# Causal attention scores in a fused attention and expert kernel: four row tiles under one exponential, split first-pass maxima, and small work moved between engines

## The chip, the cores and the metric

One core of one Trainium2 chip. The metric is the device time in microseconds of one execution; the lower the better. Everything below comes from one profiled execution of the kernel before and from its three timed runs.

## The reference, cut to what matters

The input x is 2 x 1024 tokens of 128 numbers. It is normalized to `xn`, and three things are summed: x, a gated recurrence over the tokens of `xn` (a scan, then a layer norm), and a block of attention and experts. The part that the change touches is the attention:

```python
q = _rope(split(c @ wq), pos); k = _rope(split(c @ wk), pos); v = split(c @ wv)  # 16 heads of 4 numbers
scores = jnp.einsum('bhqd,bhkd->bhqk', q, k) / jnp.sqrt(jnp.float32(HD))
scores = jnp.where(causal, scores, -jnp.inf)
attn = jax.nn.softmax(scores, axis=-1)
o = jnp.einsum('bhqk,bhkd->bhqd', attn, v).transpose(0, 2, 1, 3).reshape(b, s, L)
x = x + o @ w_up
```

It is followed by a router (softmax over 8 experts, the best two kept) and by the experts, each `silu(t @ w1) * (t @ w3) @ w2` with 256 hidden numbers. All of it is float32.

## The kernel before, in words

The 2048 tokens are four **chunks** of 512 (chunks 0 and 1 are the first sequence, 2 and 3 the second), and each chunk is four token tiles of 128. The 16 heads are four groups of four. A **unit** is one chunk and one head group, so there are 16 units, 0 to 15, in order (units 0 to 3 are chunk 0, and so on). A query chunk looks at its own keys and, in odd chunks, at those of the chunk before: a unit of an even chunk has 4 key tiles, one of an odd chunk has 8. I call them even and odd units.

To keep float32 precision on bf16 matmuls, q and k are cut in bf16 parts that sit side by side in 32 rows per head; `qkT` and `kpad` hold them transposed. `kpad` has 128 rows for each head, of which only the 32 rows of that head are not zero. The cuts are made at event `split`: those of k (L465 to L476) on GpSimd for chunks 1 to 3, those of q (L709 to L721) on VectorE.

Each unit has two passes.

- **First pass, "fills"** (TensorE L939 to L961, VectorE L734 to L744). For every query tile t and head j, the scores against all keys go to one of two PSUM buffers `s1`, 1024 columns each, with a mask added on the last 128 columns through the matmul of L959; VectorE reduces them to the negated row maximum `negm`. An even unit has 6 fills of 512 to 1024 columns, an odd unit 16 fills of 640 to 1024 columns. GpSimd (event `m`, L490 to L506) then puts the maximum, in three bf16 parts, next to q in `qst`, and TensorE transposes that to `q2T` (event `q2T`), which ScalarE copies out. The fills of unit u+1 run during the steps of unit u.
- **Second pass, "steps"** (TensorE L972 to L986, ScalarE L601 to L609). For every key tile kt, the scores are computed transposed, maximum already subtracted, one head of 512 query columns at a time (narrower for the causal tiles), in one of two `s2` buffers of 512 columns. ScalarE takes the exponential to `P`. For the four causal key tiles GpSimd zeroes the upper triangle (L511 to L516). Then event `pv` (L987 to L1004) multiplies P by v for the four heads, as four tiles of 32 array columns, and adds up in `pv`. `P` has two buffers, one per key tile. At the end of a unit event `pvout` copies `pv` to `pvs` (VectorE, L748), event `oT` transposes and divides it (L1010, L755, L758).

Between the units come, for the next chunk, `ln`, `xn`, `xT`, `qkv`, `split`, `qkT`, `kpad` (normalize, project, cut, transpose, pad by DMA), and for the chunk just done `oTT`, `up`, `rms2`, `tT`, `router`, `gate` (the output projection, a norm, the router). After the last unit comes the expert stage, 64 steps of `moe_h`, `moe_silu`, `moe_hid`, `moe_y`, with the recurrence and the output between them. It needs `t_hi` and `t_lo`, the two float32r parts of the tokens made at event `router`.

Each engine executes its instructions in the order of one list, `SCHEDULE`, made by `plan()` (L90 to L168): every event gets a planned time, worked out from constants (`UNIT_US`, `LEAD`, `PROLOGUE_AT`, `POST_AT`, ...), and the events are sorted by it. The same list serves all engines, and each picks its part; the real times come from the semaphores alone. Each queue is strictly in order: a TensorE instruction that waits holds back all behind it.

```python
                    if f >= 2:
                        pe.wait_ge(s1_free, f - 1)        # fill: its buffer must be reduced
                    if s >= 2:
                        pe.wait_ge(exp_done, s - 1)       # step: its buffer must be read
                    if heads[0] == 0 and quad >= 2:
                        act.wait_ge(pv_done, quad - 1)    # exponential: its half of P must be free
```

## Time and profile before

| what | value |
| --- | --- |
| median of 3 timed runs | 524.76 us (524.64 to 525.9) |
| the profiled execution's own time | 523.57 us |
| its span, first to last instruction | 521.7 us |
| TensorE busy / VectorE / ScalarE / GpSimd | 86% / 64% / 50% / 42% of the span |
| before unit 0 (0 to 48.7 us) | projections, cuts and first fills of chunk 0, constants |
| units 0 to 15 (48.7 to 349.1 us) | attention, with the prologues and routers of the chunks between |
| after unit 15 (349.1 us to the end) | experts, recurrence, output |

The unit borders are the ends of ScalarE's copies of `q2T`, one per unit. A busy TensorE is not one at its peak, since the ends of matmuls are modelled; idle time of an engine costs something only where others wait for it.

### The profile page before, as it was taken

What the parts mean: (1) busy time and instruction counts of PE and PEld (TensorE: products, weight loads), DVE (VectorE), ACT (ScalarE), POOL (GpSimd) and SP (SyncE); (2) the same over time, 40 slices, a digit from 0 to 9 for tenths busy, and PEclk for the clock granted to TensorE, in tenths of its full rate; (3) what the DMA queues carried; (4) which work ended last, traced back from release to release, by engine and by line L of the source; (5) the groups of instructions that cost most, each with busy time, mean ns of one, the idle gap of its engine ahead of it and who ended that gap; (6) DMA issues with size and microseconds to landing.
All of it is one profiled execution on the core that took longest, in us unless ns stands there. A gap on an engine that the chain in (4) does not pass through costs nothing.

```text
span 521.7 us, 7531 instructions
## 1 busy us (share of the span) xinstructions
PE 451.0 (86%) x2725; PEld 236.7 (45%) x2758; DVE 334.0 (64%) x569; ACT 259.9 (50%) x458; POOL 220.0 (42%) x292
## 2 busy tenths in 40 slices
PE   3465997998889889987899899889998998998996
PEld 2343543434343334553334343235565665665563
DVE  2857679896958675679997877014683653553463
ACT  2112765675576657753577567763623423423421
POOL 6513353357420422352203122036475485476464
PEclk9978999999999999999999999999999999999999
DMA  3062100000001000100004000031004003000000
GB/s 97 0 200 104 41 3 0 1 1 1 1 1 42 0 3 0 43 2 0 3 1 162 1 1 1 3 119 43 0 1 182 1 0 162 21 1 0 21 0 20
DMA packets 9155, 16.75 MB, mean 32 GB/s; under 512 B 1504, under 2 KB 8352, under 8 KB 8352
## 3 DMA queue, kind: packets, MB, share of 16 engines
q1 hardware_dynamic: 8016, 16.06, 9.1%
q8 instruction: 22, 0.36, 0.3%
q10 hardware_dynamic: 1104, 0.22, 0.2%
q14 instruction: 13, 0.11, 0.1%
HBM read 13.06 MB, written 1.11 MB: 27 GB/s over the span
## 4 chain that ended last, share of the span: by engine, by line
PE 64%; DVE 16%; ACT 10%; issue 4%; POOL 3%; DMA 1%; SPq 0%; ACTq 0%; POOLq 0%; DVEq 0%
PE pv L1001 12%; PE s L983 9%; PE pv L1075 9%; DVE negm L743 8%; ACT P L607 6%; PE s L1063 5%; PE s L1065 5%; PE s L1064 5%; PE s L957 5%; PE s L954 3%; ACT qkT L581 2%; PE s L959 2%; PE misc L1010 1%; PE misc L925 1%; PE misc L1081 1%
## 5 line engine op out<-in xcount | busy, mean ns | idle before, releaser
L607 ACT ACTIVATE P<-s 128x512 f32<-128x512 f32 (+1 forms) x304 | 165.9, 574 | 94.0 <-PE s L983 91.0
L743 DVE TENSOR_REDUCE negm<-s 128x1 f32<-128x640 f32 (+6 forms) x176 | 176.8, 1026 | 50.4 <-PE s L959 48.9
L541 POOL TENSOR_TENSOR gated_sb<-silu_sb,gate_all 128x512 f32<-128x512 f32 x64 | 84.5, 1324 | 60.9 <-ACT silu_sb L632 49.0
L983 PE MATMUL s<-q2T,kpad_words 128*128 128x512 bf16 (+3 forms) x367 | 101.7, 326 | 6.7 <-ACT P L607 4.2
L515 POOL TENSOR_SCALAR_AFFINE_SELECT P<-P 128x512 f32<-128x512 f32 x64 | 41.2, 645 | 145.1 <-ACT P L607 145.1
L1001 PE MATMUL pv<-P,vaug 128*32 128x512 f32 (+3 forms) x768 | 81.8, 498 | 4.5 <-POOL P L515 3.9
L632 ACT ACTIVATE silu_sb<-s 128x512 f32<-128x512 f32 x64 | 38.2, 599 | 92.0 <-PE s L1065 91.5
L957 PE MATMUL s<-kpad_words,qkT 128*128 128x128 bf16 (+3 forms) x254 | 69.7, 308 | 6.9 <-DVE negm L743 5.1
L1063 PE MATMUL s<-t_hi,w_hi 128*128 128x512 f32 x128 | 73.0, 571 | 0.0
L1075 PE MATMUL pv<-hid,w_sb 128*128 128x512 f32 x128 | 66.9, 605 | 7.0 <-ACT pvs L638 4.1
L983 PEld LDWEIGHTS s<-q2T,kpad_words 128*128 128x128 bf16 x384 | 32.5, 98 | 72.5 <-ACT P L607 59.4
L848 DVE TENSOR_TENSOR hid<-gated_sb,s 128x512 f32<-128x512 f32 x64 | 42.8, 681 | 34.6 <-POOL gated_sb L541 34.6
L959 PE MATMUL s<-msk,idh 128*128 128x128 bf16 x256 | 54.1, 225 | 1.1 <-DVE negm L743 1.0
L1065 PE MATMUL s<-t_hi,w_lo 128*128 128x512 f32 x128 | 50.5, 395 | 0.0
L954 PE MATMUL s<-kpad_words,qkT 128*128 128x512 bf16 x114 | 43.6, 382 | 7.8 <-DVE negm L743 6.8
L1064 PE MATMUL s<-t_lo,w_hi 128*128 128x512 f32 x128 | 50.0, 391 | 0.0
L957 PEld LDWEIGHTS s<-kpad_words,qkT 128*128 128x128 bf16 x256 | 25.8, 101 | 23.3 <-issue 8.4
L959 PEld LDWEIGHTS s<-msk,idh 128*128 128x128 bf16 x256 | 25.9, 101 | 18.0 <-issue 0.9
L1075 PEld LDWEIGHTS pv<-hid,w_sb 128*128 128x128 f32 x128 | 22.4, 188 | 21.1 <-DVE hid L848 9.1
L1064 PEld LDWEIGHTS s<-t_lo,w_hi 128*128 128x128 f32 x128 | 24.2, 189 | 15.9 <-issue 12.9
L1063 PEld LDWEIGHTS s<-t_hi,w_hi 128*128 128x128 f32 x128 | 24.1, 188 | 15.8 <-issue 13.0
L748 DVE COPY pvs<-pv 128x512 f32<-128x512 f32 x16 | 11.0, 685 | 24.8 <-PE pv L1001 24.8
(164 smaller groups left out, 462.1 us busy)
## 6 DMA issues: line engine op xcount, KB each, us to landing
gate_all<-gate_rows SPq DMA_DIRECT2D x4, 2048.0 KB, 7.3
kpad_words<-qkT SPq DMA_DIRECT2D x16, 128.0 KB, 2.5
kpad_words<-in_w SPq DMA_DIRECT2D x1, 2048.0 KB, 7.7
xin<-in_x SPq DMA_DIRECT2D x4, 256.0 KB, 4.6
w_sb<-in_w SPq DMA_DIRECT2D x1, 1024.0 KB, 9.6
out<-rec SPq DMA_DIRECT2D x2, 256.0 KB, 2.3
out<-A SPq DMA_DIRECT2D x2, 256.0 KB, 2.4
W_sb<-in_W SPq DMA_DIRECT2D x1, 128.0 KB, 9.4
```

Source lines behind the costliest of these rows:

```text
L541: pool.tensor_tensor(gated_sb[:, e % 2], silu_sb[:, e % 2], gate_all[:, n % 2, k // 2, :], ALU.mult)\
L607: act.activation(P[:, quad % 2, heads[0]:heads[-1] + 1, 0:w], s2[s % 2][:, 0:w * len(heads)].rearrange("p (j q) -> p j q", q=w), ACT.Exp, ...
L743: dve.tensor_reduce(negm[:, u % 2, t, heads[0]:heads[-1] + 1], src, axis=AX.X, op=ALU.max, negate=True).then_inc(s1_free, 1)
L954: pe.matmul(s1[f % 2][:, base:base + CHUNK], q, kpad[KPART[n - 1]][:, GH * g + j, :], start=True, stop=True)
L957: pe.matmul(s1[f % 2][:, base:base + own], q, kpad[KPART[n]][:, GH * g + j, 0:own], start=True, stop=False)
L959: last = pe.matmul(s1[f % 2][:, base + own - 128:base + own], idh[:, :], msk[:, :], start=False, stop=True)
L983: last = pe.matmul(s2[s % 2][:, w * i:w * (i + 1)], part[:, GH * g + j, 128 * (kt % TILES):128 * (kt % TILES + 1)], q2T[:, u % 2, CHUNK - ...
L1001: last = pe.matmul(pv[32 * j:32 * (j + 1), CHUNK - w:CHUNK], vaug[:, TILES * (n - n % 2) + kt, col:col + 32], P[:, quad % 2, j, 0:w], star ...
L1063: pe.matmul(dst, w_hi[:, c], t_hi[:, n, :], start=True, stop=False)
L1064: pe.matmul(dst, w_hi[:, c], t_lo[:, n, :], start=False, stop=False)
L1065: pe.matmul(dst, w_lo[:, c], t_hi[:, n, :], start=False, stop=True).then_inc(full, 1)
L1075: pe.matmul(pv[:, :], w2_sb[:, k, :], hid[:, s % HID_BUFS], start=(k == 0), stop=(k == STEPS_MOE - 1)).then_inc(y_done, 1)
```

## The change

- **Steps.** One step per key tile. `s2` becomes one buffer of four PSUM banks. The four heads' matmuls take only the 32 rows of their head, from `kpad` and from `q2T`, so they are four row tiles of the array that write four banks; one exponential of up to 2048 columns per partition reads all four. Each step now waits for the exponential of the step before. Event `pv` is planned right behind the next step for the unmasked key tiles (`PV_LAG` 0.01), half a step behind for the masked ones.
- **Fills.** `s1` becomes two buffers of 512 columns. In odd units the scores against the earlier chunk (piece 0, 16 fills of 512 columns) and against the own chunk (piece 1, 11 fills of 384 or 512 columns) are reduced apart, and VectorE takes the smaller of the two negated maxima (`m_joined`). An even unit has the 11 fills of piece 1 alone.
- **Moved from VectorE to ScalarE:** `pvout`, and the copy that makes `t_hi`. **Moved from VectorE to GpSimd:** `xn` and the cuts of q for chunks 1 to 3, the multiplication at event `tT`, and the subtraction that makes `t_lo`.
- The expert stage's three buffer pairs are cut from the new `s1` and `s2`; one of its steps instead of two is planned before the last unit's end (`EARLY`). Plan constants change with it.

```diff
-EARLY = 2
+EARLY = 1
...
-UNIT_US = [10.21, 22.65, 9.69, 21.25]
+UNIT_US = [10.0, 20.5, 9.7, 20.0]
...
-EARLY_AT = [8.55, 4.0]
+EARLY_AT = [4.0]
...
-PV_LAG = 0.38
-FILL_COST = 373.9
-STEP_COST = 3000.0
+PV_LAG = 0.01
+PV_LAG_MASKED = 0.5
+FILL_COST = 150.0
+STEP_COST = 1000.0
...
-        s1 = [ctx.enter_context(nc.psum_tensor(f"s1_{i}", [128, 1024], fp32)) for i in range(2)]
-        s2 = [ctx.enter_context(nc.psum_tensor(f"s2_{i}", [128, CHUNK], fp32)) for i in range(2)]
+        s1 = [ctx.enter_context(nc.psum_tensor(f"s1_{i}", [128, CHUNK], fp32)) for i in range(2)]
+        s2 = ctx.enter_context(nc.psum_tensor("s2", [128, GH, CHUNK], fp32))
...
-        h1 = [s1[0][:, 0:CHUNK], s1[1][:, 0:CHUNK], s2[0][:, :]]
-        h3 = [s1[0][:, CHUNK:2 * CHUNK], s1[1][:, CHUNK:2 * CHUNK], s2[1][:, :]]
+        h1 = [s1[0][:, :], s2[:, 0, :], s2[:, 2, :]]
+        h3 = [s1[1][:, :], s2[:, 1, :], s2[:, 3, :]]
...
+                elif event == "xn" and at[0]:
+
+                    n, = at
+                    pool.wait_ge(norm_steps, 6 * n + 6)
...
+                        pool.tensor_tensor(a, a, r, ALU.add).then_inc(qsplit_steps, 1)
+                        pool.memset(q[:, :, 6, :], 0.0).then_inc(qsplit_steps, 1)
...
+                elif event == "tT":
+                    n, = at
+                    pool.wait_ge(rms_steps, 4 * n + 4)
+                    pool.tensor_tensor(x2[:, :, :], x2[:, :, :], rs[:, n, 2][:, :, None].broadcast_to([128, TILES, D]),
+                                       ALU.mult).then_inc(t4_done, 1)
...
+                    act.wait_ge(s2_full, quad + 1)
+                    if quad >= 2:
                         act.wait_ge(pv_done, quad - 1)
...
+                    act.activation(P[:, quad % 2, :, 0:w], s2[:, :, 0:w], ACT.Exp, scale=0.5).then_inc(exp_done, 1)
+                elif event == "pvout":
+                    u, = at
+                    act.wait_ge(pv_done, QUADS_TO[u])
...
+                elif event == "m" and UNITS[at[0]][0] % 2:
+
                     u, = at
-                    dve.wait_ge(pv_done, QUADS_TO[u])
-                    dve.tensor_copy(pvs[:, :], pv[:, :]).then_inc(pv_evac, 1)
+                    dve.wait_ge(s1_free, FILLS_TO[u])
+                    dve.tensor_tensor(negm[:, u % 2, 1], negm[:, u % 2, 1], negm[:, u % 2, 0], ALU.min)\
+                        .then_inc(m_joined, 1)
...
+                        if piece == 0:
+                            last = pe.matmul(s1[f % 2][:, :], q, kpad[KPART[n - 1]][:, GH * g + j, :],
+                                             start=True, stop=True)
...
-                    if s >= 2:
-                        pe.wait_ge(exp_done, s - 1)
+                    if quad:
+                        pe.wait_ge(exp_done, quad)
                     part = kpad[KPART[n - n % 2 + kt // TILES]]
-                    for i, j in enumerate(heads):
-                        last = pe.matmul(s2[s % 2][:, w * i:w * (i + 1)],
-                                         part[:, GH * g + j, 128 * (kt % TILES):128 * (kt % TILES + 1)],
-                                         q2T[:, u % 2, CHUNK - w:CHUNK], start=True, stop=True)
+                    for j in range(GH):
+                        rows = slice(32 * j, 32 * j + 32)
+                        last = pe.matmul(s2[:, j, 0:w],
+                                         part[rows, GH * g + j, 128 * (kt % TILES):128 * (kt % TILES + 1)],
+                                         q2T[rows, u % 2, CHUNK - w:CHUNK], start=True, stop=True)
```

## Rows read from the trace of the kernel before

**Rows 1.** The page, part 1: busy time by engine.

```profile
PE 451.0 (86%) x2725; PEld 236.7 (45%) x2758; DVE 334.0 (64%) x569; ACT 259.9 (50%) x458; POOL 220.0 (42%) x292
```

**Rows 2.** Windows of seven units and the sum: us, busy us per engine, clock, DMA.

```profile
59.90:70.10 10.20, 9.54 (x91) 4.96 (x90) 7.10 (x9) 6.60 (x13) 4.77 (x10) 1.00 0.02 5
...
81.00:95.60 14.60, 12.06 (x91) 5.22 (x92) 12.97 (x15) 7.21 (x13) 5.28 (x11) 1.00 0.00 1
...
118.60:153.20 34.60, 28.72 (x208) 13.76 (x215) 26.78 (x49) 20.20 (x37) 16.95 (x22) 1.00 0.00 1
...
177.80:203.20 25.40, 22.39 (x162) 9.55 (x161) 16.03 (x30) 15.75 (x31) 7.51 (x13) 1.00 0.01 1
...
256.80:278.70 21.90, 21.46 (x159) 8.40 (x153) 19.01 (x29) 15.68 (x31) 3.50 (x8) 1.00 0.07 18
...
304.40:325.60 21.20, 20.30 (x146) 7.49 (x140) 16.16 (x27) 15.31 (x30) 3.56 (x8) 1.00 0.00 1
325.60:349.10 23.50, 19.81 (x135) 6.97 (x133) 1.18 (x3) 16.91 (x32) 3.82 (x6) 1.00 0.05 13
sum 300.40, PE 267.89 PEld 120.06 DVE 216.97 ACT 193.42 POOL 94.02; mean PE 16.74 PEld 7.50 DVE 13.56 ACT 12.09 POOL 5.88
```

**Rows 3.** Timeline of unit 15: start, us, engine, line, operation, idle before.

```profile
331.24 1.06 PE L1001 MATMUL pv<-P,vaug 128*32 128x512 f32 x8
...
334.29 1.06 PE L1001 MATMUL pv<-P,vaug 128*32 128x512 f32 x8
...
335.28 0.60 PE L983 MATMUL s<-q2T,kpad_words 128*128 128x512 bf16 x2
335.71 1.08 ACT L607 ACTIVATE P<-s 128x512 f32<-128x512 f32 x2 [0.72 <-PE s L983]
...
336.36 0.39 PE L983 MATMUL s<-q2T,kpad_words 128*128 128x512 bf16 x1 [0.47 <-ACT P L607]
```

**Rows 4.** Groups by form, ScalarE: count, busy us, mean ns, idle before.

```profile
L607 ACT ACTIVATE P<-s 128x512 f32<-128x512 f32 x240 | 136.0, 596 | 74.9 <-PE s L983 72.3 <-remote 0.4
...
L607 ACT ACTIVATE P<-s 128x384 f32<-128x384 f32 x64 | 30.0, 491 | 19.2 <-PE s L983 18.7
```

**Rows 5.** Timeline of unit 12: TensorE's changes of tile shape, two reductions.

```profile
266.28 2.08 DVE L743 TENSOR_REDUCE negm<-s 128x1 f32<-128x896 f32 x2
...
266.62 0.38 PE L983 MATMUL s<-q2T,kpad_words 128*128 128x512 bf16 x1
...
266.93 1.06 PE L1001 MATMUL pv<-P,vaug 128*32 128x512 f32 x8
...
267.93 0.39 PE L983 MATMUL s<-q2T,kpad_words 128*128 128x512 bf16 x1
...
268.15 0.38 PE L954 MATMUL s<-kpad_words,qkT 128*128 128x512 bf16 x1
```

**Rows 6.** Groups by form, TensorE: count, busy us, mean ns of one record.

```profile
L1001 PE MATMUL pv<-P,vaug 128*32 128x384 f32 x128 | 13.6, 497 | 2.0 <-POOL P L515 1.4 <-ACT P L607 0.5
```

**Rows 7.** Groups by form, VectorE.

```profile
L743 DVE TENSOR_REDUCE negm<-s 128x1 f32<-128x896 f32 x32 | 34.0, 1085 | 3.3 <-PE s L959 3.0
...
L748 DVE COPY pvs<-pv 128x512 f32<-128x512 f32 x16 | 11.0, 685 | 24.8 <-PE pv L1001 24.8
...
L743 DVE TENSOR_REDUCE negm<-s 128x4 f32<-128x512 f32 x8 | 5.5, 690 | 2.8 <-PE s L959 2.1 <-POOL qst L500 0.6
```

**Rows 8.** Timeline of GpSimd before the first unit.

```profile
38.16 0.72 POOL L468 TENSOR_TENSOR A<-A 128x256 f32<-128x256 f32 x1 [10.62 <-DVE vaug L702]
...
41.55 0.98 POOL L476 TENSOR_TENSOR kst<-A,kst 128x256 bf16<-128x256 f32 x1
45.60 0.26 POOL L500 CAST qst<-negm 128x16 bf16<-128x16 f32 x1 [3.07 <-DVE negm L743]
```

**Rows 9.** Timeline of GpSimd in unit 7.

```profile
191.73 0.73 POOL L468 TENSOR_TENSOR A<-A 128x256 f32<-128x256 f32 x1 [11.23 <-DVE vaug L702]
...
198.58 0.64 POOL L515 TENSOR_SCALAR_AFFINE_SELECT P<-P 128x512 f32<-128x512 f32 x1 [2.56 <-ACT P L607]
```

More of the change, by code:

```diff
@@ L126, in plan @@
         add(start[u] - Q2T_AHEAD, "q2T", u)
-        spread = shares([STEP_COST + w * len(heads) for _, heads, w in steps])
-        for k, (kt, heads, w) in enumerate(steps):
+        spread = shares([STEP_COST + w * GH for _, w in steps])
+        for kt, w in steps:
             us = UNIT_US[n]
-            add(start[u] + us * spread[k], "step", u, k, kt, heads, w)
-            if heads[0] == 0 and (kt or u):
-                lag = [j for j, s in enumerate(steps) if s[0] == kt][-1]
-                after = start[u] + us * (spread[lag] + PV_LAG / len(steps))
+            add(start[u] + us * spread[kt], "step", u, kt, w)
+            if kt or u:
+                lag = PV_LAG_MASKED if kt > TILES * (n % 2) or not kt else PV_LAG
+                after = start[u] + us * (spread[kt] + lag / len(steps))
                 add(after, "pv", u if kt else u - 1,
@@ L191 @@
 FILLS_TO = [sum(len(fills_of(n)) for n, _ in UNITS[:u + 1]) for u in range(len(UNITS))]
-STEPS_TO = [sum(len(steps_of(n)) for n, _ in UNITS[:u + 1]) for u in range(len(UNITS))]
 QUADS_TO = [sum(len_kt(v) for v in range(u + 1)) for u in range(len(UNITS))]
+JOINED_TO = [sum(n % 2 for n, _ in UNITS[:u + 1]) for u in range(len(UNITS))]
 MASKS_TO = [TILES * (u + 1) for u in range(len(UNITS))]
@@ L495, in _ @@
                     dst = maxima[:, :, GH * g:GH * (g + 1), :]
+                    own, M = negm[:, u % 2, 1], 4 * u
                     pool.wait_ge(s1_free, FILLS_TO[u])
```

138 lines of the change are left out of this document (74 added, 64 removed).

## The prediction

> **What bounds the kernel now.** I first read the page: TensorE is busy 451.0 of 521.7 us, no other engine over 334 [rows 1]. Then I cut the trace at the unit borders. The 16 units take 300.4 us; TensorE is busy 267.9 of them, VectorE 217.0, ScalarE 193.4 [rows 2]. The reader should see three kinds of unit there. In units that run odd steps beside odd fills, TensorE is full (21.46 of 21.90, 20.30 of 21.20). In unit 3, even steps beside odd fills, VectorE is the busiest (12.97 of 14.60). Unit 15 has no fills left: VectorE works 1.18 us, TensorE has slack, and yet it lasts 23.50, more than unit 14 with all its fills. There the loop step, exponential, step sets the time. The timeline of unit 15 shows it: one key tile takes 334.29 - 331.24 = 3.05 us from `pv` to `pv`, and ScalarE stands idle 0.7 us between two runs of exponentials since the next step comes late [rows 3]. The clock is at full speed (2.4 GHz, shown as 1.00) in all these windows.
>
> **A step and its exponential.** Exponentials take 596 ns for 512 columns and 491 for 384 [rows 4], so 0.82 ns a column and 0.18 us fixed. One of 2048 columns is 0.596 + 1536 x 0.00082 = 1.86 us; the four of a key tile are 2.38 us now, less what overlaps. The widths 1536, 1024, 512 give 1.44, 1.02, 0.60. The new wait makes a chain: an exponential that starts at 335.71 ends at 336.31, the next step starts 0.05 later (336.36), and the exponential of a step that starts at 335.28 starts 0.43 later [rows 3]. So a turnaround is 0.48 us if the row tiles run together, and a full key tile 1.86 + 0.48 = 2.34 us against 3.05. No row shows row tiles. The nearest one is `pv`: four column tiles in two passes each, eight records of 512 columns in 1.06 us, where eight in line at 0.22 would be 1.76 [rows 5], so those tiles overlap. I take full overlap (four steps' matmuls in the time of one, spaced 0.22 now [rows 5]); the other bound is none, 3 x 0.22 = 0.66 more per key tile. The Trainium skill, "TensorE: Matmul & The Clock Gate", Part 3, has a measured 3.07 times for four row tiles of 512 columns, which would add under 0.1 us; no run here shows it yet.
>
> Per odd unit TensorE is spared 19.5 matmuls of 512 columns (three quarters of 13312 columns), at 0.22 per 512: 4.3 us; per even unit (5120 columns) 1.6 us.
>
> **Changes of tile shape.** A step 0.31 us ahead of `pv` is 0.09 later than the usual 0.22; from the start of `pv` to that of the next step it is 1.00 us [rows 5], of which 0.84 is its own streaming (16 groups of 384 columns are busy 13.6 us [rows 6], 0.85 each, so 0.21 us per 128 columns), so 0.16. Each of 96 steps is now a shape of its own between fills and `pv`: one or two more changes, about 0.12 each, 12 to 23 us of TensorE against 8 x 4.3 + 8 x 1.6 = 47 spared. The Trainium skill, "TensorEngine Tiling (Array Packing)", Key Properties, says that a change of tiling mode drains TensorE: it speaks against the change. By it each change would cost the tail of the matmul ahead, 0.38 - 0.22 = 0.16 us, 31 us for two changes per step; the rows show 0.09 and 0.16, so the trace agrees in kind.
>
> I use 0.12 in the walks below.
>
> **The fills** keep their columns, but come in buffers of 512: 27 in place of 16 in an odd unit, 11 in place of 6 in an even one. A reduction of 896 columns takes 1085 ns, one of 512 takes 690 [rows 7], and two in line overlap 2 x 1.085 - 2.08 = 0.09 us [rows 5]: each in line costs 0.60 for 512. An odd unit's are 27 x 0.60 = 16.2 us instead of 16 x (0.163 + 832 x 0.00103 - 0.09) = 14.9. More important, VectorE now has at most two buffers, 1.2 us of work, when TensorE turns to a step and `pv`, where it had 1.9.
>
> I walk one unmasked key tile of an odd unit with four fills behind `pv`. Step at 0; `pv` at 0.34; first fill at 1.31, its reduction 1.74 to 2.43; second fill at 1.53, reduced until 3.03; third fill 2.49; fourth 3.09; next step 3.33. The exponential has been over since 2.29, so it isn't the bound: two reductions, a fill, step and `pv` are a ring of 3.33 us, with VectorE idle 0.9 of it. Five such tiles, then 2.1, 1.9 and 1.6 for the narrow ones: 22.3 us, against 21.9 and 21.2 measured for units 12 and 14 [rows 2]. The lower bound is the chain of exponentials, 5 x 2.34 + 1.92 + 1.50 + 1.08 + 1.2 for two copies = 17.4. I take 21.6, no change, since backlogs cover part of the idle 0.9, and the walk is nearest. That holds for six units. Of them unit 5 is 34.60 long with VectorE 26.78 busy [rows 2]: cuts of q (bounded by GpSimd's 4.4 us for those of k [rows 8]), the 1 us multiplication, `pvout` leave VectorE; I take -3.0 there, -1.5 for the others together: **-4.5**.
>
> - Six even units beside even fills: `pv` is planned behind two fills there, so VectorE stays fed. Tiles of 2.4, 2.0, 1.9, 1.6 and 1.1 us of copies make 9.0 against 10.20 in the shortest [rows 2]: **-7.2**.
> - Units 3 and 11: the fills bound them, 16.2 - 14.9 = +1.3 of reductions, -0.69 for the copy [rows 7], +0.6 each: **+1.2**.
> - Unit 7, odd steps beside even fills (25.40 [rows 2]): spared 4.3 of TensorE, of which the queue below takes a little: **-4.0**.
> - Unit 15: tiles 5 x 2.34 + 0.4 (one expert step) + 1.92 + 1.50 + 1.03, a tail of 1.3 and 0.7 of head: 18.6 against 23.50: **-4.9**.
> - One expert step of six matmuls moves behind the last unit: **+1.4**. ScalarE now does `pvout` ahead of its table load and first `silu`, beside VectorE before: 0 to 1.9, I take **+1.0**, since two expert steps cover part.
>
> **GpSimd's queue.** Before unit 0, cuts of k run from 38.16 to 42.53, and event `m` starts at 45.60, when the fills are in [rows 8]. The seven instructions for q, of the same kinds, follow now: 5.2 us (4.4 to 6.9), so `m` starts at 47.7: **+2.1**, and `q2T` and all units with it. `xn` of chunk 1 moves up to a microsecond, hidden by fills. In unit 7 the cuts of k start at 191.73, end 4.4 later, and a triangle follows at 198.58 [rows 9]; with q's it comes at 201.3. `pv` waits for it, TensorE and the next step behind: 0 to 2.7, I take **+1.0**. In unit 5 GpSimd has a gap there of the same size: nothing. In the expert stage it gets the multiplication and subtraction of chunk 3: **+0.5**.
>
> **Sum:** -4.5 - 7.2 + 1.2 - 4.0 - 4.9 + 1.4 + 1.0 + 2.1 + 1.0 + 0.5 = -13.4 us. The profiled execution took 523.57 (span 521.7), giving 510.2; the median, 524.76, is 1.2 above, so 511 in a measurement.
>
> **Rivals.**
> - *The fills come free of the ring.* For: the plan puts other work and the narrow tiles between, and VectorE would need only 17 of 21.6 us. Then the six odd units near 19 us each: -2.6 x 6 = -16, 495.
> - *The gains are eaten.* Even units keep their length, since there copies, `q2T` and the boundary bind (+7), and both GpSimd terms reach their upper ends (+3): 521, with a tail into no change.
> - *Slower: the two short `s1` buffers become the bound.* Place: TensorE's queue, where a fill waits for `s1_free` ahead of the next step. For: the walk gives 3.33 us against 3.05 in unit 15 and VectorE idle in each ring. If unmasked key tiles take 3.7 rather than 3.33, odd units are 24.2, +2.6 x 6 = +16, even ones gain nothing (+7): 534. It decides the sign when the ring costs 13.4 / 48 = 0.28 us more per key tile than in my sum. Against: TensorE was full before and is spared 47 us.
> - *The change doesn't do what it says:* the row tiles run one after the other. Then 0.66 per key tile on the chains, 96 x 0.66 = 63 less some that is hidden: about 560.
>
> **Numbers.** Forecast 0.55 (502 to 518), free fills 0.20, gains eaten 0.12 (of which 0.05 within 0.3%, about what a measurement of this kernel can tell from no change), short buffers 0.10, serial tiles 0.03. Faster: 0.55 + 0.20 + 0.07 = 0.82; same 0.05; slower 0.13. The range takes in half of the free fills' case and ends short of the two slower ones: 496 to 524.
>
> **What would show it.** One exponential of 1.86 us per full key tile, 96 in all; row-tile matmuls that start within 0.1 us of each other; unit 15 at 18 to 19 us with 2.34 per tile; odd units with fills at 21 to 22, TensorE's idle there put down to `negm`; even ones near 9; `m` of unit 0 after 47 us. Wrong: row tiles 0.2 us apart, odd units over 23.5 or under 20, or a granted clock below full speed in unit 15, where TensorE now idles most.

## The result, and the profile after

The changed kernel takes 550.65 us (median of 4 runs, 547.0 to 554.4) against 524.7 for the kernel before: ratio 1.049, 95% interval 1.040 to 1.058. It is slower by 26 us, where 511 was forecast and the range ended at 524. Its profiled execution took 553.4 us with a span of 551.7, exactly 30.0 more than the span of before; the sums below are made against these spans.

From the page of the changed kernel, the busy time by engine (against [rows 1]), and the granted clock in 40 slices of the span:

```profile
PE 436.6 (79%) x2730; PEld 215.4 (39%) x2758; DVE 314.4 (57%) x644; ACT 245.3 (44%) x270; POOL 247.0 (45%) x333
...
PEclk9768999997899989796999999999999999999999
```

TensorE, VectorE and ScalarE all work less than before, and the kernel is longer: what grew is idle time, and some of TensorE's work ran at half clock. The windows of the changed kernel, cut at the starts of the copies of `q2T` (units 0, 1, 3, 5, 7, 8, 9, 10, 12, 14, 15 and the sum of all 16; columns as in [rows 2]):

```profile
51.72:64.91 13.19, 11.13 (x102) 5.88 (x102) 6.89 (x11) 9.11 (x9) 2.86 (x7) 0.78 0.16 33
64.91:73.78 8.87, 8.61 (x89) 3.69 (x90) 6.93 (x13) 6.41 (x9) 4.64 (x9) 1.00 0.06 13
...
84.50:100.16 15.66, 12.13 (x90) 4.24 (x92) 13.98 (x26) 7.16 (x9) 6.52 (x11) 1.00 0.00 1
...
126.82:163.90 37.08, 28.61 (x189) 11.65 (x190) 21.80 (x47) 16.22 (x16) 21.94 (x30) 0.87 0.00 0
...
192.69:216.06 23.37, 19.78 (x160) 7.50 (x157) 11.79 (x31) 14.30 (x13) 9.53 (x18) 0.93 0.01 2
216.06:233.50 17.44, 11.25 (x93) 4.54 (x90) 7.55 (x14) 6.41 (x7) 10.99 (x21) 0.80 0.00 1
233.50:250.78 17.28, 11.99 (x130) 6.75 (x130) 8.18 (x15) 10.39 (x13) 6.21 (x11) 1.00 0.15 31
250.78:270.81 20.03, 15.74 (x103) 7.12 (x105) 11.76 (x23) 7.36 (x11) 6.33 (x12) 0.74 0.01 1
...
285.42:308.54 23.12, 18.83 (x151) 5.91 (x152) 18.58 (x39) 13.09 (x11) 3.41 (x8) 1.00 0.01 2
...
332.98:356.00 23.02, 17.24 (x142) 5.26 (x140) 17.60 (x38) 13.44 (x11) 3.35 (x8) 1.00 0.00 1
356.00:378.54 22.54, 15.27 (x138) 5.87 (x135) 0.48 (x2) 16.18 (x15) 3.23 (x6) 1.00 0.14 57
sum 326.82, PE 253.18 PEld 99.80 DVE 205.21 ACT 178.92 POOL 112.61; mean PE 15.82 PEld 6.24 DVE 12.83 ACT 11.18 POOL 7.04
```

Units 8, 9 and 10 of the kernel before, cut in the same way (not among the rows of the prediction):

```profile
203.24:216.04 12.80, 11.41 (x127) 6.70 (x120) 7.46 (x10) 9.76 (x17) 3.50 (x8) 1.00 0.17 38
216.04:226.74 10.70, 10.24 (x99) 6.06 (x92) 8.46 (x12) 6.77 (x14) 6.14 (x11) 1.00 0.03 7
226.74:242.01 15.27, 12.43 (x106) 6.62 (x112) 12.47 (x21) 7.23 (x15) 5.05 (x11) 1.00 0.01 2
```

Unit by unit the 30.0 us are: +3.7 before unit 0; units 0 to 2 together -0.2; units 8 to 10 +16.0; the six odd units with fills of odd units (4 to 6, 12 to 14) +12.2, of which +10.3 in chunk 1 and +1.9 in chunk 3; units 3 and 11 +0.8; unit 7 -2.0; unit 15 -1.0; the expert stage +0.6. So the ring of the clean chunk 3 is nearly what was walked, and most of the loss is in chunks 1 and 2, where prologues and post stages stand among the units. Of the 16.0 us of units 8 to 10, TensorE's idle time makes 11.1 and its busy time 4.9, though it has fewer matmuls to do there: part of that work ran at half clock.

Four places in the timeline of the changed kernel (start, us, engine, line, operation, idle before): ahead of unit 0, in unit 8, in unit 14 and in unit 15.

```profile
27.20 3.13 POOL L471 TENSOR_SCALAR xn<-xin,mv,sc 128x128 f32<-128x128 f32 x4
30.39 1.12 PE L957 MATMUL misc<-idf,xn 128*128 128x128 f32 x4 [4.09 <-POOL xn L471]
...
217.81 0.73 POOL L479 TENSOR_TENSOR A<-A 128x256 f32<-128x256 f32 x1
...
221.66 0.72 POOL L489 TENSOR_TENSOR A<-A 128x256 f32<-128x256 f32 x1
...
225.21 0.72 POOL L499 TENSOR_TENSOR qst<-A,qst 128x256 bf16<-128x256 f32 x1
225.88 1.22 POOL L541 TENSOR_SCALAR_AFFINE_SELECT P<-P 128x512 f32<-128x512 f32 x2
226.62 1.94 PE L1039 MATMUL pv<-P,vaug 128*32 128x512 f32 x8 [5.69 <-issue]
...
229.69 1.02 ACT L643 ACTIVATE P<-s 128x1024 f32<-128x1024 f32 x1 [7.83 <-PE s L1022]
...
337.03 0.40 PE L1022 MATMUL s<-q2T,kpad_words 32*128 32x512 bf16 x4
337.36 1.06 PE L1039 MATMUL pv<-P,vaug 128*32 128x512 f32 x8
337.48 1.88 ACT L643 ACTIVATE P<-s 128x2048 f32<-128x2048 f32 x1 [0.26 <-PE s L1022]
...
338.35 0.60 PE L991 MATMUL s<-kpad_words,qkT 128*128 128x512 bf16 x2
338.78 1.89 DVE L789 TENSOR_REDUCE negm<-s 128x1 f32<-128x512 f32 x3 [0.87 <-PE s L991]
339.53 0.39 PE L991 MATMUL s<-kpad_words,qkT 128*128 128x512 bf16 x1 [0.57 <-DVE negm L789]
340.13 0.39 PE L991 MATMUL s<-kpad_words,qkT 128*128 128x512 bf16 x1 [0.21 <-DVE negm L789]
340.45 0.39 PE L1022 MATMUL s<-q2T,kpad_words 32*128 32x512 bf16 x4
...
359.60 0.39 PE L1022 MATMUL s<-q2T,kpad_words 32*128 32x512 bf16 x4 [1.25 <-ACT P L643]
360.05 1.88 ACT L643 ACTIVATE P<-s 128x2048 f32<-128x2048 f32 x1
...
361.98 0.39 PE L1022 MATMUL s<-q2T,kpad_words 32*128 32x512 bf16 x4 [0.74 <-ACT P L643]
```

What to see. In unit 14 the ring stands as it was walked: from one step to the next it is 340.45 - 337.03 = 3.42 us (3.33 forecast; the tiles around it take 2.63, 3.58 and 3.42), VectorE idle 0.87 in it, TensorE waiting twice for a reduction. In unit 15, without fills, it is 361.98 - 359.60 = 2.38 us (2.34 forecast), and the four row tiles take 0.39 together, as one such matmul did [rows 5]. In unit 8 GpSimd is in the cuts of chunk 3 from 217.81 to 225.93, twelve instructions, with two triangles queued behind; TensorE stands still for 5.69 us (the view names no releaser, but the `pv` that follows is the one that needs the first triangle) and ScalarE for 7.83; by its end the clock is halved (the window from 225.01 below): the eight records of `pv` take 1.94 us, not 1.06.

TensorE's waits in the whole changed kernel (engine, line, who, us in total, times, longest):

```profile
PE s L995 <- DVE negm L789: 15.5, 39, 1.1
PE s L991 <- DVE negm L789: 12.3, 34, 0.7
PE misc L1007 <- POOL qst L532: 10.0, 6, 3.0
```

Before, the first two were 5.1 and 6.8 us. Counted among the units alone they are 25.7 us in 68 waits, against 7.9 in 19 before. Before, no unit had a stretch at half clock (1.2 GHz). After, one reaches about 6 us into unit 0 (mean clock 0.78), and six more stand between it and the expert stage. The two longest and the sum of the six, in windows of the changed kernel:

```profile
225.01:231.84 6.83, 5.22 (x30) 2.33 (x34) 1.90 (x5) 1.02 (x1) 3.60 (x9) 0.51 0.00 0
252.31:262.56 10.25, 8.90 (x52) 4.36 (x54) 4.07 (x8) 4.05 (x5) 2.57 (x3) 0.51 0.00 1
sum 34.14, PE 30.26 PEld 12.99 DVE 12.67 ACT 14.48 POOL 12.80; mean PE 5.04 PEld 2.16 DVE 2.11 ACT 2.41 POOL 2.13
```

30.3 us of TensorE's work at half clock would have taken 15.1 at full clock. So these six cost at most 15 us, the one in unit 0 (4.9 us of work) at most 2.5, and all of them less where TensorE would have waited anyway.

### The profile page after: what moved, and what is told of

It reads as the page before. It is cut to its first block, busy times and chain, and to the rows that moved or that the text cites. A ratio compares the mean times of both kernels' runs of the same rounds, so it can differ in the third digit from the quotient of the medians.

```text
span 551.7 us, 7487 instructions
## 1 busy us (share of the span) xinstructions
PE 436.6 (79%) x2730; PEld 215.4 (39%) x2758; DVE 314.4 (57%) x644; ACT 245.3 (44%) x270; POOL 247.0 (45%) x333
## 4 chain that ended last, share of the span: by engine, by line
PE 51%; DVE 18%; POOL 11%; issue 9%; ACT 8%; DMA 1%; another core or an unknown queue 1%; ACTq 0%; POOLq 0%; DVEq 0%
DVE negm L789 12%; PE pv L1039 9%; PE pv L1113 9%; ACT P L643 5%; PE s L1103 4%; PE s L1101 4%; PE s L1102 4%; PE s L995 4%; PE s L1022 3%; PE s L991 3%; PE misc L963 2%; POOL P L541 2%; PE s L997 2%; PE misc L1119 1%; POOL gated_sb L577 1%
## 5 line engine op out<-in xcount | busy, mean ns | idle before, releaser
L789 DVE TENSOR_REDUCE negm<-s 128x1 f32<-128x512 f32 (+3 forms) x304 | 189.5, 658 | 86.5 <-PE s L997 58.7
L643 ACT ACTIVATE P<-s 128x2048 f32<-128x2048 f32 (+1 forms) x96 | 139.2, 1450 | 119.7 <-PE s L1022 119.6
L1039 PE MATMUL pv<-P,vaug 128*32 128x512 f32 (+3 forms) x768 | 85.8, 520 | 11.0 <-issue 5.7
L995 PE MATMUL s<-kpad_words,qkT 128*128 128x128 bf16 (+3 forms) x247 | 68.6, 320 | 17.3 <-DVE negm L789 15.5
L995 PEld LDWEIGHTS s<-kpad_words,qkT 128*128 128x128 bf16 x256 | 26.1, 103 | 70.8 <-DVE negm L789 55.8
L997 PE MATMUL s<-msk,idh 128*128 128x128 bf16 x256 | 52.4, 232 | 1.5 <-DVE negm L789 0.7
L991 PE MATMUL s<-kpad_words,qkT 128*128 128x512 bf16 x109 | 40.9, 396 | 14.1 <-DVE negm L789 12.3
L1022 PE MATMUL s<-q2T,kpad_words 32*128 32x512 bf16 (+3 forms) x384 | 34.5, 349 | 7.8 <-ACT P L643 6.1
L1102 PEld LDWEIGHTS s<-t_lo,w_hi 128*128 128x128 f32 x128 | 24.2, 189 | 15.9 <-issue 12.9
L991 PEld LDWEIGHTS s<-kpad_words,qkT 128*128 128x128 bf16 x128 | 11.2, 97 | 48.9 <-DVE negm L789 41.5
L1039 PEld LDWEIGHTS pv<-P,vaug 128*32 128x32 f32 x768 | 15.9, 111 | 34.0 <-issue 30.9
```

Source lines behind the costliest of these rows:

```text
L643: act.activation(P[:, quad % 2, :, 0:w], s2[:, :, 0:w], ACT.Exp, scale=0.5).then_inc(exp_done, 1)
L789: dve.tensor_reduce(negm[:, u % 2, piece, t, heads[0]:heads[-1] + 1], src, axis=AX.X, op=ALU.max, negate=True).then_inc(s1_free, 1)
L991: last = pe.matmul(s1[f % 2][:, :], q, kpad[KPART[n - 1]][:, GH * g + j, :], start=True, stop=True)
L995: pe.matmul(s1[f % 2][:, base:base + own], q, kpad[KPART[n]][:, GH * g + j, 0:own], start=True, stop=False)
L997: last = pe.matmul(s1[f % 2][:, base + own - 128:base + own], idh[:, :], msk[:, :], start=False, stop=True)
L1039: last = pe.matmul(pv[32 * j:32 * (j + 1), CHUNK - w:CHUNK], vaug[:, TILES * (n - n % 2) + kt, col:col + 32], P[:, quad % 2, j, 0:w], star ...
```

## The experiments

The theories: the loss comes from the short `s1` buffers (the prediction's slower rival), from the moves to GpSimd and ScalarE, from the single, long step, or from the constants of the plan. Some kernels take a part out of the changed kernel, the others put one part into the kernel before. Their medians stand against 524.7 to 524.8 for the kernel before on the same chips; a number in square brackets is a 95% interval of the ratio.

**1. The cuts of q back on VectorE** (from the changed kernel):

```diff
 (gpsimd, "split")
-                        S, a, r, q = 7 * n, A1[:, 0], A2[:, 0], qst[:, n % 2]
-                        pool.tensor_tensor(a, a, r, ALU.add).then_inc(qsplit_steps, 1)
...
 (vector, "split")
-                    if n:
-                        continue
```

> The changed kernel with one thing undone: the cuts of q of chunks 1 to 3 are on VectorE again. Theory A (GpSimd's queue: the longer cuts hold back a triangle of P, TensorE stands still behind pv, and its clock then falls): unit 8 goes from 17.4 us to 13, the stall of 5.7 us ahead of pv is gone, half-clock stretches after unit 7 vanish, units 8 to 10 together from 54.7 to about 42, the whole about 532. Theory B (the short fill buffers are what costs, the stall is a detail): only the stall itself comes back, 5 to 6 us, about 545.

Measured: 551.7 us, 1.054 [1.047, 1.060]. **2. All moved small work back** (`xn`, cuts, `tT`'s multiplication, `t_lo`, `t_hi`, `pvout`), each as here:

```diff
 (scalar)
-                elif event == "pvout":
-                    u, = at
-                    act.wait_ge(pv_done, QUADS_TO[u])
...
 (vector)
+                elif event == "pvout":
+                    u, = at
+                    dve.wait_ge(pv_done, QUADS_TO[u])
+                    dve.tensor_copy(pvs[:, :], pv[:, :]).then_inc(pv_evac, 1)
```

> The changed kernel with all moved small work back where it was: xn, cuts of q, the tT multiplication, t_lo, t_hi and pvout on VectorE. The steps, the one exponential and the split fills stay. Theory A: the moves cost all that was lost and more, so the rest is a gain: under 520. Theory B: the steps and fills themselves lose: odd units beside odd fills at 23 or more, the whole between 530 and 545. VectorE gets 37 us of work back, so units 5 and 13 would be longer than in a_qcut.

Measured: 551.8 us, 1.050 [1.045, 1.055]. Neither gives anything back in sum. In 1, unit 8 does shrink from 17.4 to 14.2 us, near the 13 of theory A, with a wait of 3.1 us for a reduction in place of the 5.69; but unit 9 grows from 17.3 to 19.0 and unit 10 stays at 20.0. In 2, unit 0 begins at 49.4 instead of 51.7 and units 4 to 6 take 5.0 us less, but units 8 to 10 stay long (15.8, 17.3, 20.3 us), and units 0, 11, 13 and 15 take 8 us more in all. 44.4 us of TensorE's work in the units of 2 ran at half clock, against 35.2 in the changed kernel (30.3 and 4.9 above), so the clock may hide a gain. In sum the moves aren't the loss inside this kernel; without the clock that isn't shown.

**3. Steps with 128 rows again,** everything else as changed:

```diff
-                                         part[rows, GH * g + j, 128 * (kt % TILES):128 * (kt % TILES + 1)],
-                                         q2T[rows, u % 2, CHUNK - w:CHUNK], start=True, stop=True)
+                                         part[:, GH * g + j, 128 * (kt % TILES):128 * (kt % TILES + 1)],
+                                         q2T[:, u % 2, CHUNK - w:CHUNK], start=True, stop=True)
```

> The changed kernel with steps that use all 128 rows of kpad and q2T again, four matmuls in line, all else the same. If row tiles overlap and their changes of shape are cheap, a step's matmuls go from 0.40 to 1.04 us and the chain of each key tile gets 0.64 longer where it binds: 10 to 40 us slower than the changed kernel. Theory C (changes of tile shape, or an array that is three quarters idle for the clock's gate, are what costs): not slower, and fewer half-clock stretches.

Measured: 577.8 us, 1.100 [1.097, 1.104]. The row tiles save 27 us as long as one score buffer is used. With 14 below, where steps and buffer together are worth nothing, they pay for the single buffer and not for more.

**4. All the moves alone,** put into the kernel before; **5. only `pvout` and `t_hi` on ScalarE,** put into it. The edits are those of the change, word for word; the core of 5:

```diff
-                    dve.tensor_copy(pvs[:, :], pv[:, :]).then_inc(pv_evac, 1)
+                    act.activation(pvs[:, :], pv[:, :], ACT.Copy).then_inc(pv_evac, 1)
-                    dve.tensor_copy(t_hi[:, n, :], tTf[:, :]).then_inc(t_split, 1)
+                    act.activation(t_hi[:, n, :], tTf[:, :], ACT.Copy).then_inc(t_split, 1)
```

> The kernel before with only the moves of small work made (xn, cuts of q, tT, t_lo to GpSimd; pvout, t_hi to ScalarE). Theory A: the same queueing on GpSimd as in the changed kernel: start of unit 0 later by 2 to 4 us, a wait of TensorE behind a triangle in unit 7 or 8: 5 to 15 us slower than before (530 to 540). Theory B: the moves help, since VectorE is relieved: 515 to 522.

> The kernel before with only pvout and t_hi moved to ScalarE. b_moves took 532.6 with GpSimd's share as well. If GpSimd's queue made all of those 8 us, this one is at 523 to 526; if pvout behind the exponentials on ScalarE holds pv back, 528 or more.

Measured: 532.6 us, 1.014 [1.010, 1.019], and 526.5 us, 1.002 [1.000, 1.004]. GpSimd's share thus costs about 6 us where the rest is intact, ScalarE's 0 to 2 (its interval reaches down to no change). In 4, TensorE waits 6.6 us in two waits for `xn` on GpSimd.

**6. `pv` half a stretch behind its step** in the plan, in the changed kernel:

```diff
-PV_LAG = 0.01
+PV_LAG = 0.5
```

> The changed kernel with pv of the unmasked key tiles planned half a step behind the next step instead of right behind it (PV_LAG 0.5), so that two fills come between. Theory B (ring: step and pv back to back let VectorE run dry, 0.9 us per key tile): a full key tile goes from 3.42 and 3.58 us in unit 14 to about 2.9, odd units beside odd fills from 23 to 21, the whole about 535. Theory D (the single exponential is what costs: a step waits for all of it, and ScalarE's copies for TensorE stand behind it): within 5 us of the changed kernel, and units 8 to 10 stay at 54 to 55 us together.

Measured: 544.2 us, 1.038 [1.035, 1.040]: -6.5 us, where theory B wanted about 535. Units 12 and 14 shrink to 21.8 and 20.8 us, as B wanted for odd units; units 8 to 10 stay at 55.8, as D said. The place of `pv` directly behind the step is a part of the loss, in the units with odd steps and fills.

**7. Steps in two halves** of two heads, each with its own banks and an exponential of 1024 columns:

```diff
-                    act.activation(P[:, quad % 2, :, 0:w], s2[:, :, 0:w], ACT.Exp, scale=0.5).then_inc(exp_done, 1)
+                    act.activation(P[:, quad % 2, own, 0:w], s2[:, own, 0:w], ACT.Exp, scale=0.5).then_inc(exp_done, 1)
```

> The changed kernel with each step cut in two halves of two heads: two row tiles, then one exponential of up to 1024 columns, each half waiting for its own two banks alone, pv behind the second half. Theory D: TensorE is ahead by half a step, no turnaround is left on the chain (two exponentials of 1.03 us per full key tile, 1.96 in all, instead of 1.88 + 0.5), copies on ScalarE wait at most 1 us; units 8 to 10 from 55 to 45, unit 15 from 22.5 to 19, the whole 525 to 535. Theory B: the fills' ring is broken too by pv's new place, so it reads like a_lag5; only a difference to a_lag5 speaks for D. Theory A (GpSimd's queue): no change in units 8 and 5.

Measured: 556.6 us, 1.062 [1.056, 1.068]. Two buffers for the scores don't help in this form; the halves also move `pv` behind the second half and the masked ones to 0.2 of a stretch, so it isn't a test of the buffers alone. One row of TensorE's waits of this kernel shows what took over; the longest of the five stands in unit 8 again, where GpSimd is in the cuts until 224.6 us:

```profile
PE pv L1041 <- POOL P L543: 11.8, 5, 6.0
```

**8. The split fills alone,** put into the kernel before: same lists of fills, same joining minimum, two buffers of 512 columns.

```diff
-    if n % 2 == 0:
-        return [(0, [0, 1, 2, 3], 128), (1, [0, 1, 2, 3], 256), (2, [0, 1], 512), (2, [2, 3], 512),
...
+    out = [(t, [j], 0) for t in range(TILES) for j in range(GH)] if n % 2 else []
...
-FILL_COST = 373.9
+FILL_COST = 150.0
```

> The kernel before with only the fills split: pieces of 512 columns at most in the same two buffers, the own and the earlier chunk's maxima joined by a minimum; steps, exponentials and all small work as before. Theory B: VectorE has 1.2 us of work in hand instead of 1.9 and 128 reductions more at 0.06 to 0.1 us: 8 to 20 us slower (533 to 545). Theory D: the split costs only the reductions' own 0.6 us per unit where VectorE binds: 525 to 529.

Measured: 538.4 us, 1.026 [1.024, 1.029]: +13.7 us by this part alone. Is it the depth, or the number of reductions (304 for 176)?

**9. The same fills in four buffers of 512 columns,** in the four banks that the kernel before had for them; **10. the same four buffers, but TensorE only three fills ahead** (the second diff, against 9):

```diff
-                    if f >= 2:
-                        pe.wait_ge(s1_free, f - 1)
+                    if f >= 4:
+                        pe.wait_ge(s1_free, f - 3)
-                    own = 128 * (t + 1)
+                    own, off = 128 * (t + 1), CHUNK * (f % 2)
-                            base = own * i
+                            base = off + own * i
```

```diff
-                    if f >= 4:
-                        pe.wait_ge(s1_free, f - 3)
+                    if f >= 3:
+                        pe.wait_ge(s1_free, f - 2)
```

> The kernel before with the split fills of the change (68 to 96 shorter fills and reductions a pair of groups instead of 32 to 44), but in four 512-column buffers, the same four banks that the kernel before had as two of 1024 columns; TensorE waits for the reduction four fills back instead of two. The same fills in two buffers of 512 columns gave 538.4 us, +13.7. Theory of depth (the half-size ring lets TensorE run only one 512-column reduction ahead, so each delay of either engine is paid): 525 to 530 us. Rival, number (each further reduction and each turn between the engines costs, whatever the depth: more instructions, the joining minimum ahead of m): 535 to 539 us.

> The kernel before with split fills in four 512-column buffers, but TensorE let only three fills ahead instead of four (two ahead: 538.4, four: 520.9, both +-1.5). Theory of depth: most of the 17.5 us comes back with the first step of slack, 523 to 529. Rival (the banks, not the number of fills ahead, are what matters: two kernels that write each bank's two halves in turn): 520 to 522.

Measured: 520.9 us, 0.992 [0.989, 0.995], **0.8% faster than the kernel before,** and 527.2 us, 1.004 [1.002, 1.006]. So the number of reductions isn't the cost; with two, three and four fills ahead the same work takes 538.4, 527.2 and 520.9 us. TensorE's waits for reductions, first with two buffers, then with four:

```profile
PE s L973 <- DVE negm L753: 14.8, 30, 3.6
...
PE s L969 <- DVE negm L753: 6.8, 19, 0.8
```

```profile
PE s L973 <- DVE negm L753: 6.9, 10, 3.7
```

With two buffers it is 21.6 us in 49 waits; with four, 6.9 in 10, and the fills of 512 columns no longer stand among the seven longest.

**11. The plan's prologue times moved with the units** (the changed kernel), since in the shorter plan chunk 3's prologue had slid from the start of unit 8 into it; **12. the plan's `UNIT_US` of before,** in the changed kernel:

```diff
-PROLOGUE_AT = [0.0, -31.68, 50.47, 100.26]
+PROLOGUE_AT = [0.0, -31.68, 48.7, 90.9]
```

```diff
-UNIT_US = [10.0, 20.5, 9.7, 20.0]
+UNIT_US = [10.21, 22.65, 9.69, 21.25]
```

> The changed kernel with one line of the plan changed: PROLOGUE_AT = [0, -31.68, 48.7, 90.9] for [0, -31.68, 50.47, 100.26], so that the last chunk's qkT transposes are planned at the start of unit 8 again (121.9 against a start of 122.0), as the plan before had them (131.3 against 131.4), instead of 9.3 us into it, among the post stage of chunk 1 and on the same misc bank. Theory E (the fixed times of PROLOGUE_AT, left behind by the smaller UNIT_US, are what lengthens units 8 to 10 from 38.8 to 54.7 us): units 8 to 10 come back to 40 to 44 us, the whole to about 539 (536 to 542). Rival F (those units are long because of ScalarE's 1.88-us exponentials in front of its evacuations and of the half-speed clock, wherever the plan puts the prologue): units 8 to 10 stay at 52 to 56 us and the whole within 2 us of the changed kernel's 550.7.

> The changed kernel with UNIT_US = [10.21, 22.65, 9.69, 21.25] of the kernel before, so that every event without a place in a unit (prologues, post stages, the gate's steps, w's pieces) falls on the same step of the same unit as in the plan before. Theory E: units 8 to 10 from 54.7 back to 40 to 44 us and unit 4 to 6 some us shorter as well; whole 533 to 541. Rival F (the order is not the cause): units 8 to 10 stay at 52 to 56, whole 548 to 553.

Measured: 556.4 us, 1.060 [1.054, 1.066], and 549.0 us, 1.046 [1.042, 1.050]. As sums both miss, and E as it was worded falls. By unit they do say something: units 8 and 9 together shrink from 34.7 to 25.6 us in 11 and 26.4 in 12 (23.5 in the kernel before), so the displaced prologue is what lengthened these two. Unit 10 doesn't come back (21.2 and 18.3 us, 15.3 before), so that units 8 to 10 end at 46.8 and 44.7, short of the 40 to 44 that E wanted; and chunk 1 (units 4 to 7) grows from 115.9 to 129.1 and 121.2 us. Why it does was not looked into: in 11 the prologue's load moved into it, in 12 its own order is that of before.

**13. Three edits together** (11, `PV_LAG` 0.5, cuts of q on VectorE); **14. only the new steps and split fills left** (12, `PV_LAG` 0.5, all moves undone). Beside the diffs above, both have

```diff
-PV_LAG = 0.01
+PV_LAG = 0.5
```

> The changed kernel with three edits together: PROLOGUE_AT as in a_at, PV_LAG 0.5 (pv behind the next step's fills; alone it gave -6.5 us), and the cuts of q on VectorE again (alone 0 within 2 us). Theory E and the theory of pv standing right behind its exponential add up: 550.7 - 12 - 6.5 = about 532 (527 to 536). Rival F: only the pv part, 543 to 546.

> The changed kernel with only its score steps (row tiles, one exponential) and its split fills left: UNIT_US of the kernel before, PV_LAG 0.5, and all the moved small work back on VectorE. Against b_fills (538.4 us; the kernel before with the split fills in two short buffers) it differs in the steps alone, beside STEP_COST and EARLY. Theory S (the new steps gain little once the short buffers bind, and lose what a single score buffer and the halved clock cost): 532 to 542 us, units 12 to 15 within 3 us of b_fills' 96.9. Rival P (the plan, pv's place and the moves are the whole of the loss beyond the fills, and the steps gain what was forecast): 520 to 529 us.

Measured: 540.1 us, 1.026 [1.021, 1.032], between the two forecasts; and 540.3 us, 1.031 [1.025, 1.036], theory S. Against 8 (538.4), which it differs from by the steps (and by `PV_LAG`, `STEP_COST` and `EARLY`), 14 is 1.9 us slower, which is inside the noise of the two: **the new steps are worth nothing** in sum. Chunk 3 gains (units 12 to 15 90.6 us, against 96.9 in 8); unit 10 loses (20.3 against 15.9, at a mean clock of 0.66), and unit 0 starts 1.1 later and chunk 1 is 1.7 longer. In unit 10 TensorE is busy 17.64 us against 13.30 in 8, which is all of the 4.4 us that the unit lost, and about 38 us of the units of 14 lie at half clock, against 3.4 in 8:

```profile
235.79:251.66 15.87, 13.30 (x108) 6.50 (x112) 13.29 (x27) 7.32 (x15) 4.55 (x9) 1.00 0.01 2
```

```profile
238.68:258.95 20.27, 17.64 (x105) 7.20 (x105) 14.24 (x27) 6.24 (x8) 4.52 (x10) 0.66 0.00 1
```

So it isn't shown that the steps save nothing at a full clock: what they saved may have gone to the clock. Why the clock falls in unit 10 with these steps and not in 8 stays open.

**15. The changed `UNIT_US` on top of the split fills** (kernel 8), **16. on top of 9, 17. alone in the kernel before:**

```diff
-UNIT_US = [10.21, 22.65, 9.69, 21.25]
+UNIT_US = [10.0, 20.5, 9.7, 20.0]
```

> The kernel before with the split fills in two 512-column buffers (b_fills, 538.4 us) and the change's UNIT_US, which shifts the prologues and post stages by up to 9 us against the units, with the steps and pv as before. Theory of the plan: units 8 to 11 go from 56.0 to over 62 us, whole 544 or more. Rival (the shifted plan costs nothing where ScalarE's work comes in 574-ns pieces and the scores have two buffers, so that the loss in units 8 to 10 comes from the new steps): 537 to 541, units 8 to 11 at 55 to 58.

> The kernel before with split fills in four buffers (520.9 us) and the change's UNIT_US. With two buffers the same edit of the plan cost 12.5 us (538.4 to 550.9). Theory of slack (without a buffer ahead every shift of an event against the fills stops TensorE, with two more ahead it doesn't): 521 to 525 us. Rival (the shifted order costs the same whatever the depth, through misc and GpSimd's splits): 530 to 536.

> The kernel before with the change's UNIT_US and nothing else. Theory of slack (its two 1024-column buffers hold as much as four short ones): 525 to 530 us. Rival (the order costs 12 us by itself, so that this one edit of constants is a part of the change's loss on its own): 534 to 539.

Measured: 550.9 us, 1.048 [1.045, 1.051]; 532.1 us, 1.014 [1.009, 1.018]; 537.8 us, 1.026 [1.023, 1.028]. Four constants cost 12.5, 11.1 and 13.0 us, whatever the buffers. The theory of slack, by which four buffers would hide them, falls. One place where it happens is in the timeline of kernel 17, the kernel before with these constants, in unit 8 (from 203.12):

```profile
204.79 0.41 DVE L711 TENSOR_TENSOR A<-A 128x256 f32<-128x256 f32 x1
...
208.04 0.83 DVE L721 TENSOR_TENSOR qst<-A,qst 128x256 bf16<-128x256 f32 x1
...
208.79 2.34 DVE L743 TENSOR_REDUCE negm<-s 128x2 f32<-128x1024 f32 x2
...
210.14 0.22 PE L957 MATMUL s<-kpad_words,qkT 128*128 128x128 bf16 x1 [2.64 <-DVE negm L743]
...
211.13 0.87 ACT L607 ACTIVATE P<-s 128x384 f32<-128x384 f32 x2 [3.10 <-PE s L983]
```

The plan puts the cuts of chunk 3 at 100.26 + 21 = 121.26. With the old constants unit 8 begins at 4 x 10.21 + 4 x 22.65 = 131.44, so they fall into the middle of unit 7, an odd unit beside few fills (its VectorE is busy 16.03 of 25.40 us [rows 2]; GpSimd's cuts there from 191.73, [rows 9]). With the new ones it begins at 122.0, and in the trace the cuts run inside unit 8, a short unit beside the next unit's fills. The reduction waits behind 4.1 us of cuts, TensorE's next fill for it (2.64 us), the next steps behind the fill, ScalarE for them; and the rest of the prologue now falls into unit 9. The two windows of kernel 17 (the rows of before are above):

```profile
203.12:216.45 13.33, 10.53 (x91) 5.73 (x88) 10.71 (x16) 6.41 (x14) 7.91 (x13) 0.87 0.01 1
216.45:233.75 17.30, 14.38 (x131) 8.89 (x124) 8.64 (x12) 10.70 (x18) 6.64 (x12) 0.90 0.14 31
```

Units 8 and 9 together take 30.6 us instead of 23.5. Of these 7.1 us, 3.9 are more idle time of TensorE (5.7 for 1.8) and 3.3 more busy time, since two stretches of 3.4 us run at half clock there. The same cuts are the 8.1 us of GpSimd in unit 8 of the changed kernel above, with triangles behind them. Which other displaced event makes the remaining 6 us (chunk 3 is longer by 6.0 in kernel 17) wasn't looked for by a run, and stays open. `UNIT_US` also changes the pace at which fills and steps are planned in every unit, so the displaced blocks need not be all of it.

**18. ScalarE's moves** (the diff of 5) **on top of 9:**

> The best version so far (the kernel before with split fills in four 512-column buffers, 520.9 us) with pvout and t_hi on ScalarE as in the change. Alone on the kernel before that was +1.7 (0.0 to +2.1 us). Theory: VectorE is the engine that the shortened fills wait for, so taking 16 copies of 685 ns off it gains 1 to 4 us: 517 to 520. Rival: nothing or a loss as alone: 520 to 524.

Measured: 522.2 us, 0.994 [0.992, 0.996]. No gain over 520.9: taking 16 copies off VectorE gives nothing once there are four buffers. Kernel 9 stays the best.

## Why the prediction was wrong, point by point

Two steps of the prediction failed. It took the odd units' fills as "no change" (21.6 us a unit), and in the kernel before the split fills in short buffers alone cost 13.7 us. And it priced every unit in the order of the trace of before, the even units at -7.2 us together, while the change rewrites the constants that make the order: those constants alone cost 13.0 us in the kernel before, and the even units came out at +15.8.

The parts in their order, each against the line above: split fills in short buffers +13.7 (8); the new steps +1.9 (14 against 8); the changed `UNIT_US` with `pv` directly behind the step +11.5 (2 against 14); the moves -1.1 (changed kernel against 2). That is 26.0, the measured difference, as it must be, since each part is the step from one kernel to the next. The single differences have intervals of 1 to 5 us, and the parts don't simply add: undoing `UNIT_US` alone gave 1.6, `PV_LAG` alone 6.5, both with the moves 10.4. So the 11.5 is a price of the pair; in the changed kernel the larger share of it goes with `PV_LAG`.

- **The fills, "I take 21.6, no change".** The ring was walked rightly, to 3.33 (3.42 measured), and then overruled by "backlogs cover part". In chunk 3 that was off by little (23.12 and 23.02 us for units 12 and 14). In kernel 8, with nothing else changed, it was +13.7, of which 10.4 lie in the six odd units with odd fills. What was not priced is that two short buffers bind beyond the steady ring: TensorE's waits for reductions go from 11.9 us in 20 before to 21.6 in 49, and the loss shrinks to 2.4 and turns into a gain of 3.8 with three and four fills ahead. That it is VectorE's other work, an event of 0.4 to 4 us, that empties the short ring is the likely reading; no run took that work away. The slower rival named this place and gave 0.28 us per key tile as the deciding size and 0.10 as its chance. That chance was far too low for a walk whose ring (3.33) was already above what full tiles took before (3.05 in unit 15 [rows 3], 3.10 to 3.27 in unit 14).
- **"Six even units -7.2".** They came out at +15.8, the largest miss. Chunk 0's were -0.2 (unit 1 at 8.87, near the 9 forecast; unit 0 at 13.2); chunk 2's were +16.0. The failed step is an omission: every price was put into the place of the trace of before, while the change rewrites the constants from which places are computed. Runs 15 to 17 price it at 11 to 13 us in their kernels, and runs 11 and 12 bring units 8 and 9 back by 8 to 9 us when the order is put right. Unit 10's +4.8 is another matter: it takes 14.7 us in kernel 17 and 17.4 to 21.2 in every kernel with the new steps, with half clock in it (mean 0.74 in the changed kernel).
- **GpSimd in unit 7, "0 to 2.7, I take +1.0".** The same error: the cuts no longer lie in unit 7 but in unit 8, and there TensorE stood still for 5.69 us. Undoing the move gave nothing in sum, though (runs 1 and 2): on VectorE the block stops the reductions instead (3.1 us in run 1, 2.64 in kernel 17). The harm is more in where the block stands than in whose it is.
- **Unit 5, -3.0:** it took 37.08 against 34.60. Twelve cuts in a block on GpSimd from 149.5 to 157.6, with a triangle behind them; "In unit 5 GpSimd has a gap there of the same size: nothing" was wrong for the new order. But the unit stays at 37.9 with the cuts of q back on VectorE (run 1), takes 34.4 with `pv` later (run 6), and 37.2 in kernel 8: the fills and `pv` lengthen it as well, so the block isn't shown to be the cause.
- **Unit 15, "18.6".** Its pace per full tile, 2.38, was right, and so was overlap of the row tiles. The unit took 22.54. Of the 3.9 us over, 1.9 are `pvout` and the table load of 1.28 us at its end, which the sum held apart; 1.45 are the first masked tile, which from step to step takes 372.99 - 369.62 = 3.37 instead of 1.92, since `pv` waits 0.45 for its triangle and the early expert step's six matmuls stand ahead of the next step; 0.5 is the head. Unit and expert stage together: -1.0 + 0.6 = -0.4, against -4.9 + 1.4 + 1.0 + 0.5 = -2.0 forecast. The walk left out the triangles (three waits of 0.30 to 0.56 us) and had 0.4 for the whole expert step.
- **Unit 7, -4.0:** -2.0, at a mean clock of 0.93. **Units 3 and 11, +1.2:** +0.8. Right.
- **`m` of unit 0, +2.1:** the row gives 49.80 for 45.60, but the cause is different in half. The cuts of q took 4.2 us on GpSimd, and `xn`, given 0 as "hidden by fills", 3.13 instead of 1.12 us, with TensorE waiting 4.09 for it. Unit 0 began +3.7 late.
- **Changes of tile shape, 0.12 each.** In unit 14 `pv` follows the step by 0.33, where equal matmuls follow by 0.22, and the next fill follows `pv` by 0.99, where its streaming is 0.84: 0.11 and 0.15. The Trainium skill, "TensorEngine Tiling (Array Packing)", Key Properties, says that such a change drains TensorE; the trace agrees in that a delay is there. 0.26 us in each of 96 tiles would be 25 us of TensorE by these two, an estimate and at the top of the 12 to 23 that the prediction put against the 47 us spared; it costs time only where TensorE is what binds.
- **The clock, taken as full throughout.** "What would show it" looked for a drop in unit 15, "where TensorE now idles most". None came there (15.27 busy of 22.54, 68%), and unit 8 has the smaller share (11.25 of 17.44, 65%). The drops came in unit 0 and in chunks 1 and 2, the clearest one round the wait of 5.69. Of the 14 us that kernel 8 loses the clock is at most 1.7 (3.4 us at half clock among its units). In kernel 17 it may be up to 7 of the 13: three stretches of 3.4 us, worth 5.1 at most, and about 5 us of unit 0, worth 2.3. But kernel 16 pays for the same constants without it: in its profiled execution no unit is at half clock, and it takes 528.9 us against 520.2 of 9. In the changed kernel the clock may add up to 15 us to what the waits cost; no run here held the clock up to tell how much.
- **Rivals.** Serial row tiles are excluded (0.39 for four, and 27 us lost in run 3, where the matmuls stand in line). Free fills (495) are excluded by the six odd units at +12.2 together. "Gains eaten" (521) named the even units as a place, but kept their length where they grew by 15.8. "Short buffers" (534) named the fills rightly and left out the rest.

## What to carry to other kernels

When a change moves the constants of a planned order, work out from the plan, before anything is priced, in which unit every block of other work now falls; four constants, put alone into the kernel before, cost as much as the largest part of the code did. A buffer ring that is halved is priced by running the old kernel's other work against it, not by its steady pace, and memory taken from a ring that was two deep is paid for in each interruption. If the walk of the new steady state comes out longer than the old one, let the chances say so.
